# A table of pairs with 3126 rows of 3128 pairs, and group keys spread one step earlier, in a four-layer graph kernel

**Profiler page.** How to read it: one execution, slowest core, us unless ns; L and a number is a source line. 1 busy time by engine, 2 the same in 40 slices (tenths; PEclk the granted TensorE clock), 3 DMA queues, 4 the chain that set the end, 5 groups by cost and what they waited for, 6 DMA issues and landing times. The chain is left out here.

```text
span 3484.7 us, 69264 instructions
## 1 busy us (share of the span) xinstructions
PE 2978.0 (85%) x19702; PEld 2385.9 (68%) x19703; DVE 2742.2 (79%) x5981; ACT 2291.3 (66%) x3192; POOL 2104.3 (60%) x1629
## 2 busy tenths in 40 slices
PE   3788788888877999999999999999999976657656
PEld 3677677777766888888888888888888841114256
DVE  6678888888877999999999999999999973450064
ACT  3678587877847888888888888888888832230000
POOL 4037888888866777777777777777777720000000
PEclk9999799899988999999999999999999987798878
DMA  9953222222213333333333333333333369999830
GB/s 402 422 188 36 12 15 16 14 15 15 15 6 67 52 50 52 52 52 50 52 52 51 52 52 52 50 52 52 51 51 52 52 242 426 425 389 377 362 139 6
DMA packets 265841, 397.89 MB, mean 114 GB/s; under 512 B 149901, under 2 KB 200836, under 8 KB 259252
## 3 DMA queue, kind: packets, MB, share of 16 engines
q0 software_dynamic: 149184, 124.54, 21.1%
q1 hardware_dynamic: 100180, 199.71, 16.9%
q10 hardware_dynamic: 16416, 72.92, 5.1%
HBM read 264.96 MB, written 132.05 MB: 114 GB/s over the span
## 5 line engine op out<-in xcount | busy, mean ns | idle before, releaser
L577 POOL DMA_INDIRECT both<-kept x782 | 1295.9, 1657 | 443.4 <-issue 205.1
L916 PEld LDWEIGHTS ps<-prod,big 128*128 128x128 f32 x7840 | 1134.3, 190 | 136.8 <-DVE prod L1283 133.2
L916 PE MATMUL ps<-prod,big 128*128 128x170 f32 x7840 | 1183.2, 310 | 22.2 <-DVE prod L1283 16.7
L585 POOL DMA_INDIRECT kept<-feat_dram,kept x782 | 760.8, 973 | 279.8 <-issue 232.2
L907 PE MATMUL ps<-prod,onehot 128*128 128x320 f32 x3920 | 719.4, 339 | 133.5 <-ACT onehot L665 116.2
L660 ACT ACTIVATE big<-iota_b,kept 128x640 f32<-128x640 f32 x1029 | 779.0, 815 | 13.6
L907 PEld LDWEIGHTS ps<-prod,onehot 128*128 128x128 f32 x3920 | 639.6, 207 | 167.9 <-issue 121.1
L665 ACT ACTIVATE big<-big 128x2560 f32<-128x2560 f32 x196 | 458.1, 2337 | 275.3 <-PE ps L916 275.2
L981 PE MATMUL ps<-w2mix,kept 65*128 65x384 f32 x1568 | 559.3, 500 | 21.6 <-ACT kept L712 21.6
L1455 DVE TENSOR_REDUCE kept<-kept 128x80 f32<-128x1280 f32 x392 | 562.0, 1474 | 0.0
L981 PEld LDWEIGHTS ps<-w2mix,kept 65*128 65x128 f32 x1568 | 284.1, 191 | 179.7 <-issue 23.5
(11 more groups left out here) (232 smaller groups left out, 2988.8 us busy)
## 6 DMA issues: line engine op xcount, KB each, us to landing
both<-big POOLq DMA_DIRECT2D x40, 2000.0 KB, 96.2
big<-both SPq DMA_DIRECT2D x50, 1600.0 KB, 10.7
adj_w<-kept ACTq DMA_DIRECT2D x32, 800.0 KB, 33.3
big<-adj_w SPq DMA_DIRECT2D x32, 800.0 KB, 12.1
big<-adj_w ACTq DMA_DIRECT2D x32, 800.0 KB, 11.7
kept<-keys_dram SPq DMA_DIRECT2D x196, 128.0 KB, 3.0
kept<-in_wT SPq DMA_DIRECT2D x196, 128.0 KB, 3.0
adj_c<-kept ACTq DMA_DIRECT2D x42, 400.0 KB, 32.5
```

What stands on the lines that cost most here:

```text
L577: pool.indirect_dma_start(both, bass.IndirectOffsetOnAxis(ap=sc_idx[:, c:c + 1], axis=0), sc_val[:, c // 2, c % 2, :], None, compute_op=AL ...
L585: pool.indirect_dma_start(gath[:, s % 2, k, :], None, feat_dram, bass.IndirectOffsetOnAxis(ap=src_i[:, 4 * s + k:4 * s + k + 1], axis=0)). ...
L916: mm = pe.matmul(part_sums(part, MSG), onehot[:, q, k, part * P:(part + 1) * P], prod[:, q, k, 0:HI * MSG], start=False, stop=False, skip_ ...
```

**Timings so far.**

- time, median of 3 runs: 3483.51 us (3475.79 to 3485.16)
- profiled execution, its own time: 3486.41 us
- its span: 3484.7 us
- busy: PE, DVE, ACT, POOL: 2978.0, 2742.2, 2291.3, 2104.3 us
- adds of POOL (L577), busy, mean: 782 instructions, 1295.9 us, 1657 ns
- zeroing of `both`, DMA issues: 40 of 2000 KB
- loads of `both` (half blocks): 50 of 1600 KB
- stores of `adj_w` halves: 32 of 800 KB
- loads of `adj_w` halves: 2 x 32 of 800 KB, 12.1 and 11.7 us to landing
- HBM read and written: 264.96 MB and 132.05 MB

**Reference program.**

```python
# layer 0: MLP with batch norm on [h, segment_sum(edge_attr_32, src)]
x = x + mlp_bn(concat([h, segment_sum(edge_attr_32, src, 3125)]))
# layer 1: per edge, a 64-wide radial net of the weight mixes h[src] with directions of edge_attr_3
x = x + segment_sum(messages(h[src], edge_weight, edge_attr_3), dst, 3125)
# layer 2: three rounds over the normalized weights
out = h
for _ in range(3):
    out = clip(0.9 * segment_sum(norm[:, None] * out[src], dst, 3125) + 0.1 * h, 0, 1)
x = x + out
# layer 3: three rounds over the normalized edge counts (and self loops), each with relu and batch norm
for i in range(3):
    z = batchnorm(relu(segment_sum(wn[:, None] * z[src], dst, 3125)), gammas[i], betas[i])
x = x + z
```

**Modification.** The table has TROWS = 3126 rows of TCOLS = 3128 pairs; keys are source * 3128 + destination, and padding edges point at node 3125. Loads, stores and streamed halves are cut to 1600 and 1528 columns, and the last row block to 54 rows. The columns of the buffers that no load fills are set to zero once. In PE's first stage the spread of a group's keys moves from odd steps to the even step ahead of each.

```diff
-BIG = NP * NP
+TROWS = NODES + 1
+TCOLS = -(-TROWS // 8) * 8
+TABLE = TROWS * TCOLS
+BIG = -(-TABLE // (ZERO_PIECES * 2 * P)) * (ZERO_PIECES * 2 * P)
+WIDE = (HALF, TCOLS - HALF)
-EIGHTH = NP // 8
+EIGHTH = TCOLS // 8
...
-            eng.dma_start(slots[:, j % 8, :],
-                          adj_w[m * P:(m + 1) * P, half * HALF:(half + 1) * HALF]).then_inc(s_blk[j % 8], 16)
+            eng.dma_start(slots[:, j % 8, 0:WIDE[half]],
+                          adj_w[m * P:(m + 1) * P, half * HALF:half * HALF + WIDE[half]]).then_inc(s_blk[j % 8], 16)
...
-                sp.dma_start(big[:, j % 4, :],
-                             pairs_of[m * P:(m + 1) * P, half * NP:(half + 1) * NP]).then_inc(s_ld[j % 4], 16)
+                rows = min(P, TROWS - m * P)
+                sp.dma_start(big[0:rows, j % 4, 0:2 * WIDE[half]],
+                             pairs_of[m * P:m * P + rows, half * NP:half * NP + 2 * WIDE[half]]).then_inc(s_ld[j % 4], 16)
...
-                    act.dma_start(adj_w[m * P:(m + 1) * P, half * HALF:(half + 1) * HALF],
-                                  w_to).then_inc(s_wout[t], 16)
+                    act.dma_start(adj_w[m * P:(m + 1) * P, half * HALF:half * HALF + WIDE[half]],
+                                  w_to[:, 0:WIDE[half]]).then_inc(s_wout[t], 16)
...
                     merge_hop(g, slot, 2)
                 elif not is_last(s):
                     merge_open(g, slot)
-                if k4 % 2 and not is_last(s, 4):
-                    spread_keys(g + 1, 1 - slot)
+                if k4 % 2 == 0 and not is_last(s, 4):
+                    spread_keys(g + 2, slot)
                 scatter0(s, k4, 2)
                 scatter0(s, k4, 3)
...
+            link(V.memset(big[:, 1:4:2, 2 * WIDE[1]:NP], 0.0))
             V.tensor_tensor(zn[:, :, :], h[:, :, :], over_f(dinv[:, 0, :]), ALU.mult).then_inc(s_z, 1)
```

More of the change, by code:

```diff
@@ L489, in load_ring @@
                              adj_c[lo:lo + n * P, :].rearrange("(b p) n -> p b n", p=P)).then_inc(s_ringc[q], 16)
-            pairs_of = both[0:BIG, :].rearrange("(s d) o -> s (d o)", d=NP)
+            pairs_of = both[0:TABLE, :].rearrange("(s d) o -> s (d o)", d=TCOLS)
             for j in range(2 * NA):
@@ L600, in _ @@
                         add(c)
-            eighths = both[0:BIG, :].rearrange("(s d) o -> s (d o)", d=EIGHTH)
+            eighths = both[0:TABLE, :].rearrange("(s d) o -> s (d o)", d=EIGHTH)
             pool.wait_ge(s_ridx, 1)
@@ L1204, in _ @@
             dve.wait_ge(s_in["idxT"], 32)
-            V.scalar_tensor_tensor(out=keyT, in0=srcT, scalar=float(NP), in1=dstT, op0=ALU.mult, op1=ALU.add)
-            link(V.scalar_tensor_tensor(out=keyT_i, in0=srcT, scalar=float(NP), in1=dstT, op0=ALU.mult, op1=ALU.add))
+            V.scalar_tensor_tensor(out=keyT, in0=srcT, scalar=float(TCOLS), in1=dstT, op0=ALU.mult, op1=ALU.add)
+            link(V.scalar_tensor_tensor(out=keyT_i, in0=srcT, scalar=float(TCOLS), in1=dstT, op0=ALU.mult, op1=ALU.add))
             V.tensor_scalar(digit_i[:, 0, :], keyT_i, 16, None, ALU.arith_shift_right)
@@ L1211, in _ @@
             dve.wait_ge(s_in["idx"], 32)
-            link(V.scalar_tensor_tensor(out=key[:, :], in0=src_i[:, :], scalar=float(NP), in1=dst_i[:, :],
+            link(V.scalar_tensor_tensor(out=key[:, :], in0=src_i[:, :], scalar=float(TCOLS), in1=dst_i[:, :],
                                         op0=ALU.mult, op1=ALU.add))
@@ L1519, in _ @@
                     link(V.tensor_tensor(slot_no[:, :], row_max[:, :, 0], row_max[:, :, 1], ALU.max))
-                    V.tensor_scalar(flag[:, :], slot_no[:, :], float(CAP), None, ALU.is_gt).then_inc(s_flag, 1)
+                    V.scalar_tensor_tensor(out=flag[:, :], in0=slot_no[:, :], scalar=float(CAP), in1=valid[:, :],
+                                           op0=ALU.is_gt, op1=ALU.mult).then_inc(s_flag, 1)
                 copy_sums(r)
@@ L1567, in _ @@
                 link(V.tensor_scalar(whole[SLOTS:P, :], whole[SLOTS:P, :], 9, None, ALU.arith_shift_right))
+                if e == 0:
+                    V.memset(over16[:, TCOLS:NP], 0.0)
                 V.tensor_copy(over16[:, e * EIGHTH:(e + 1) * EIGHTH], whole).then_inc(s_over, 1)
@@ L1625, in chunks @@
         return a.reshape((CH, P) + a.shape[1:]).swapaxes(0, 1).reshape(P, -1)
-    src, dst = (chunks(k, NP - 1) for k in ("src", "dst"))
+    src, dst = (chunks(k, NODES) for k in ("src", "dst"))
     w = chunks("edge_weight", 0)
```

**Predicted.** The prediction took DVE's loop to bind the first stage, POOL's adds to cap its gain, PE the message stage and DMA the unpack stage. 38 + 10 + 2.6, about 50 us, gave 3434 us, 8 times in 10 between 3412 and 3463.

**After the run.** The kernel needs nearly the same time, 0.2% less.

| | before | after |
|---|---|---|
| time, median of 20 runs each | 3482.4 us | 3475.6 us |
| ratio, with its 95% interval | | 0.998 (0.9972 to 0.9988) |
| profiled execution, its span | 3484.7 us | 3479.0 us |
| the 392 adds ahead of the first gather: start to end | 222.1 to 1023.4 us, 801.4 us | 212.9 to 1057.5 us, 844.6 us |
| feature table stored (issue of the store) | 1051.95 us | 1023.54 us |

The change is faster by 0.2%, 7 us, clear of the noise, where 50 us had been forecast. The first stage did become faster: the waits from 400 to 900 us of the kernel after no longer show ACT behind the spread. What is left of the loop is PE behind DVE's products (columns: engine, line and what it waited for; us, times, longest us). These answer to the earlier trace rows.

What follows compares the result with a forecast made beforehand.

Steps and rivals of the forecast that it cites:

- The loop by the spread: First stage: ACT waits for PE's key spread, PE for ACT's one-hots; 81.8 and 66.7 us lost from 400 to 900 us.
- DVE's own loop: First stage: mark, one-hots and products, each behind a hop of PE, should bind at about 16.2 us for four steps.
- the zeroing: Before POOL's adds: zeroing 4.5% fewer bytes in some 200 us lets the adds start 9 us earlier.
- The two paces of the prediction: First stage, four steps: 17.1 us now, about 16.2 us once DVE's loop binds; 40 us by 49 rounds.
- The slower way out that was named: First stage: ACT's Squares slip behind PE's early spread, 0.7 us for each of 98 groups, near 3532 us; slower 0.03.
- POOL allows about 42 us: Border to the message stage: adds ending near 1022 us start 9 us earlier, table near 1055; caps the gain, 38 taken.
- The unpack stage: Unpack stage: DMA-bound at 427 GB/s; 3.8 MB less of table and 0.6 MB less of weights give 10 us.
- the stage is DMA-bound to its end: Unpack stage: bound by DMA at 427 GB/s, so fewer bytes were taken as time saved, 10 us with the weights.
- The streamed rounds: Two streamed rounds of 26.2 MB each lose 2.2%, 1.3 us each where loads end last, 2.6 us in the sum.
- The message stage: Stage after the first: bound by PE and unchanged, no gain of its own.

**Why the prediction was wrong.**

**The loop by the spread was read rightly.** The prediction said that ACT waits for the key spread, PE for ACT's one-hots, and that an earlier spread takes ACT's idle time out until DVE's own loop binds. After the change ACT no longer waits for the spread, and PE waits for DVE's products instead. The size was too large: 40 us were forecast for the loop and 9 for the zeroing (of which 38 were taken for both), and the feature table was stored 28.4 us earlier for both together, and 22.8 us earlier with the early spread alone. The two paces of the prediction, 17.1 and 16.2 us for each of 49 rounds, make 44 and not 40 us, too. It also left out the clock: from 500 to 800 us the granted clock was 0.92 before and with the new table alone, and 1.00 after and with the early spread alone. How much of the faster stage is clock and how much is the missing wait was not separated. The slower way out that was named, PE stuck in the early spread, does not show among the waits.

**The step that failed is "POOL allows about 42 us".** That is the room that the prediction saw for the message stage to start earlier, before the end of POOL's adds would hold it back. It took POOL's adds to keep their pace of 2.04 us (801 us for 392), start 9 us earlier, and so end 9 us earlier. They started 9.2 us earlier and ended 34 us later, at 1057.5 us instead of 1023.4, because they took 844.6 us. The gathers of the message stage stand behind them in POOL's queue: they started at 1057.8 us instead of 1058.5, and the 28 us of the first stage were gone. That is the main cause of the outcome. With the last 40 of those adds left out of the changed kernel (the table then lacks their edges), the message stage started 24.8 us earlier than in the changed kernel and the time was 3457.1 us against 3488.3 of the kernel before, 0.84% under it where the change itself is 0.2% under it.

**Why the adds got longer.** The trace before already held it: adds that began with DVE idle took 1.54 us, and the 79 that began under DVE's product took 0.44 us more on average, 34.6 us in sum. After the change about as many begin under it (82), but earlier in its run, and they lose 0.67 us each, 54.9 us in sum. Those that begin under DVE's subtraction that makes the low parts of the edge rows now meet its beginning and lose 16.2 us in sum instead of 2.1. These two account for 34 of the 38 us by which adds grew. That it is the rhythm and not the table is shown from both sides: with the early spread alone, on the old table, the adds took 850 us and the kernel 3493.0 us against 3487.9 of the kernel before; with the table alone they took 797 us and the kernel 3480.0 us. That it is the product is shown by cutting the product to a quarter: adds fell from 1793 to 1658 ns, and what they lose under the product from 54.9 to 2.5 us, while PE ran faster (a single run). The Trainium skill, in SBUF — State Buffer, section "Who interferes with whom", says that a DVE instruction with two SBUF inputs contends with a GpSimd instruction that reads SBUF. The adds read their row numbers and values from there, and these durations agree. Why an earlier spread brings adds and products together at just these moments was not tested. Nor is it settled why waits for an earlier add to land rose by 14 us; they do so with the spread alone as well. With the 38 us they make more than the 43.2 us, as the other idle time of POOL between adds fell by 8 us.

**The unpack stage gave 4 us where 10 were forecast.** The bytes were counted nearly rightly (3.7 MB less of the table, where the prediction has 3.8), and the full blocks gave 3.9 of their expected 5.5 us. The last block, 54 rows instead of 128, should have given about 4.5 us and gave 0.3. The step that failed here is that the stage is DMA-bound to its end. DVE works through the half blocks in order, and each of its steps needs room that the store of an earlier half of the counts (`adj_c`) has to free. The timeline of DVE's last three steps, and of PE's work on the last loads, which it begins as they land, first before and then after:

```profile
3121.93 2.97 PE L1122 MATMUL ps<-big,zring 128*32 128x512 f32 x8 [1.80 <-DMA big<-both]
...
3126.19 1.82 DVE L1513 TENSOR_REDUCE row_max<-big 128x1 f32<-128x1600 f32 x1 [2.36 <-DMA adj_c<-prod]
3126.89 2.97 PE L1122 MATMUL ps<-big,zring 128*32 128x448 f32 x8 [1.99 <-DMA big<-both]
...
3128.82 1.81 DVE L1513 TENSOR_REDUCE row_max<-big 128x1 f32<-128x1600 f32 x1
...
3131.45 1.81 DVE L1513 TENSOR_REDUCE row_max<-big 128x1 f32<-128x1600 f32 x1
```

```profile
3120.06 2.98 PE L1127 MATMUL ps<-big,zring 128*32 128x448 f32 x8 [0.97 <-DMA big<-both]
3120.23 1.82 DVE L1519 TENSOR_REDUCE row_max<-big 128x1 f32<-128x1600 f32 x1 [1.24 <-DMA adj_c<-prod]
...
3122.87 1.81 DVE L1519 TENSOR_REDUCE row_max<-big 128x1 f32<-128x1600 f32 x1
...
3125.49 1.81 DVE L1519 TENSOR_REDUCE row_max<-big 128x1 f32<-128x1600 f32 x1
```

Before the change, the last two loads of the table had landed by 3121.9 and 3126.9 us, and DVE came to them at 3128.8 and 3131.5 us. After it, the last load had landed by 3120.1 us, and DVE came to it at 3125.5 us. What held DVE was the store of counts, which the changed kernel makes as wide as before, and behind that its own steps of 2.6 us each. DVE ended last, at 3134.2 and 3128.2 us, and the streams started 0.2 us behind it. So a last load that lands earlier gains nothing there.

The short block did not load at the full rate either. These stretches are first the kernel before, with its last full blocks on their way, then the kernel after, with the 54-row loads (the last three numbers are PEclk, DMA share and GB/s).

```profile
3118.00:3126.00 8.00, 5.11 (x15) 1.27 (x13) 3.11 (x3) 3.28 (x2) 0.00 (x0) 1.00 0.99 417
```

```profile
3113.00:3118.00 5.00, 3.10 (x10) 0.80 (x9) 1.72 (x1) 1.63 (x1) 0.00 (x0) 1.00 0.65 207
```

The Trainium skill, in DMA: Bandwidth & Descriptors, section "Why a DMA increments its semaphore by 16 and not by 1", says that a transfer is spread over the largest number of engines up to 16 that divides the slowest dimension of both its sides. By that rule it is 9 for 54 partitions and 16 for 128. A DMA share of 0.65 and 207 GB/s, with some stores among them, agree with that; a block of 64 rows was not tried.

**The streamed rounds.** Forecast 2.6 us; the two rounds did give 1.9 us (63.4 to 63.0 and 83.6 to 82.1), and the turn between them, off the loads, took 2.2 us more. That is its 50 matmuls, at a lower granted clock: 0.85 from 3216 to 3225 us before, 0.68 from 3210 to 3220 us after. The prediction had no term for it. They are in the chain that ended last, before and after:

```profile
3217.44 6.46 PE ps L1108 x50
```

```profile
3211.10 8.62 PE ps L1113 x50
```

**The message stage** was forecast unchanged, and was: 1765.5 and 1764.4 us from the first gather to the first load of the table.

In sum, in the profiled executions: 0.8 us at the border, 1.1 in the message stage, 4.1 in the unpack stage, 0.3 given back, 5.7 us in all.

**What to carry to other kernels.**

Before a stage is shortened, look at every queue whose next work stands behind it, and at its margin at the border: POOL had 35 us before the change, and a forecast that uses that margin up has to ask whether the queue's pace stays the same. The pace of indirect DMAs of POOL depends on what DVE runs as they begin, so a change to the other engines' rhythm alone can move it by 5 to 6% (from 801 to 845 and 850 us for 392 adds). A smaller last load saves time only if the work behind it waits for its landing: here, before the change, DVE came to the last two halves of the table 6.9 and 4.6 us after they had landed.

**What the runs showed of the hardware.**

- An accumulating indirect DMA of 128 pairs occupies POOL for 1.54 us when DVE is idle as it begins. Begun under a TENSOR_TENSOR of DVE with both inputs in SBUF, it lasts longer by nearly what is left of that instruction: 2.65 us when begun 0.25 us into one of 1.49 us. Under one-hot TENSOR_SCALARs it was 0.15 us longer on average.
- A row pitch of 25024 instead of 25600 bytes changed nothing in these adds: 1623 against 1626 ns in the message stage.
- Loads of 54 partitions moved 207 GB/s at a DMA share of 0.65, where full ones had 417 at 0.99.
- One extra add in every second step of the message stage cost 4.9 us each, though POOL is busy there only 80% of the time without them.
- With PE's matmuls of the first stage packed denser by the early spread, the granted clock from 500 to 800 us was 1.00, and 0.92 without it, on either table.
